# Inverse roots of q and k: shifted bits and three Newton steps on VectorE in place of a power on GpSimd

### Which function is being tuned?

```python
def _rmsnorm(t, w):                 # t: (8, heads 16, 1024, 16), float32
    eps = jnp.finfo(t.dtype).eps
    return t * jax.lax.rsqrt(jnp.mean(t * t, axis=-1, keepdims=True) + eps) * w

xn = _layernorm(x)                  # x: (8, 1024, 256)
q = _rmsnorm(heads(xn @ wq + bq), qn_w)
k = _rmsnorm(heads(xn @ wk + bk), kn_w)
...                                 # scores, mask of a window of 64, softmax, values, wo
out = x + attention + experts       # experts: top 2 of 8, gelu(c @ W1) @ W2, scattered back
```

### What does the change do?

The mean, the power and their steps leave POOL; DVE computes half the mean, a first value of the inverse root from the shifted bits of it, and three Newton steps, each of three small instructions on 128x32 elements. Each but the last waits for the one before it by a semaphore (`step`). POOL then waits for `rms_ready` in place of `ss_ready`. `inverse_root` follows `square_sums` in DVE's order in the loop and in the tail.

```diff
+    ROOT_BITS = float(0x5F3759DF - (1 << 22) - (1 << 31))
...
-            def rms_norm(t, base):
+            def rms_norm(t):
                 pool.wait_ge(s["qk_biased"], t + 1)
                 nc.gpsimd.tensor_tensor(sq, qkb[:, :], qkb[:, :], ALU.mult).then_inc(s["sq_ready"], 1)
-                wait("ss_ready", t + 1)
-                step(nc.gpsimd.tensor_scalar(rms[:, :], ss[:, :], 1.0 / DH, RMS_EPS, ALU.mult, ALU.add), base)
-                step(nc.gpsimd.tensor_tensor(rms[:, :], rms[:, :], minus_half[:, :].to_broadcast([P, 2 * H]),
-                                             ALU.pow), base)
+                pool.wait_ge(s["rms_ready"], t + 1)
                 pool.wait_ge(s["qw_ready"], t + 1)
...
             def square_sums(t):
                 dve.wait_ge(s["sq_ready"], t + 1)
-                V.tensor_reduce(ss[:, :], sq.rearrange("p (h d) -> p h d", d=DH), AX.X,
-                                ALU.add).then_inc(s["ss_ready"], 1)
+                step(V.tensor_reduce(ss[:, :], sq.rearrange("p (h d) -> p h d", d=DH), AX.X, ALU.add), cur[0])
...
+            def inverse_root(t):
+                y, y_bits = rms[:, :], rms[:, :].bitcast(I32)
+                step(V.tensor_scalar(half_ms[:, :], ss[:, :], 0.5 / DH, 0.5 * RMS_EPS, ALU.mult, ALU.add), cur[0])
+                step(V.tensor_scalar(y_bits, half_ms[:, :].bitcast(I32), 1, None, ALU.logical_shift_right), cur[0])
+                step(V.tensor_scalar(y_bits, y_bits, -1.0, ROOT_BITS, ALU.mult, ALU.add), cur[0])
+                for k in range(3):
+                    step(V.tensor_tensor(root_t[:, :], half_ms[:, :], y, ALU.mult), cur[0])
+                    step(V.tensor_tensor(root_t[:, :], root_t[:, :], y, ALU.mult), cur[0])
+                    last = V.scalar_tensor_tensor(y, root_t[:, :], 1.5, y, ALU.subtract, ALU.mult)
+                    if k < 2:
+                        step(last, cur[0])
+                last.then_inc(s["rms_ready"], 1)
...
                 rows_lo(i + 1)
                 square_sums(i + 1)
+                inverse_root(i + 1)
                 expert_evicted(i)
                 weights_low(i)
...
                 if t + 1 < NT:
                     square_sums(t + 1)
+                    inverse_root(t + 1)
                 for g in gs[2:4]:
                     combine(g)
```

More of the change, by code:

```diff
@@ L100, in attention_and_experts @@
         rms = sb("rms", [P, 2 * H])
+        half_ms = sb("half_ms", [P, 2 * H])
+        root_t = sb("root_t", [P, 2 * H])
         qz = sb("qz", [P, DC, 2, 2, WIN])
@@ L202, in attention_and_experts @@
             sel_ready prefix_ps ends_ready ends_ps ends_built ends_mm perm_built perm_scaled perm_mm order_ready xn_written
-            gap_ready gap_exp wtop_ready xs_ready xT_ps xT_ready qk_ps qk_biased sq_ready ss_ready qw_ready
+            rms_ready gap_ready gap_exp wtop_ready xs_ready xT_ps xT_ready qk_ps qk_biased sq_ready qw_ready
             qkn_ready v_ps v_ready qkT_ps khalo_ready q_kept k_kept s_ps max_ready
@@ L448, in _ @@
             gather(0, base0)
-            rms_norm(0, base0)
+            rms_norm(0)
             wait("gT_ps", 1)
             gather(1, base0)
-            base0 += 4
+            base0 += 2
             def expert_rows(u):
@@ L476, in turn @@
                 keys_and_x(i)
-                rms_norm(i + 1, base)
+                rms_norm(i + 1)
                 stage(i + 2)
@@ L484, in _ @@
             with pool.Fori(1, MIXED) as i:
-                turn(i, base0 + i * 3)
-            base0 += MIXED * 3
+                turn(i, base0 + i)
+            base0 += MIXED
             steps[0] = 0
@@ L507, in _ @@
                 if t + 1 < NT:
-                    rms_norm(t + 1, base0)
+                    rms_norm(t + 1)
                 for g in gs[4:]:
@@ L846, in _ @@
             rows_lo(0)
+            inverse_root(0)
             dve.wait_ge(s["gap_exp"], 1)
@@ L859, in _ @@
             base += steps[0]
-            PER = 1 + 1 + 1 + 1
+            PER = 1 + 1 + 1 + 1 + 12
             def maxima(t):
```

### What did one profiled run look like?

How to read it: one execution, slowest core, us unless ns; L and a number is a source line. 1 busy time by engine, 2 the same in 40 slices (tenths; PEclk the granted TensorE clock), 3 DMA queues, 4 the chain that set the end, 5 groups by cost and what they waited for, 6 DMA issues and landing times.

```text
span 1585.4 us, 39918 instructions
## 1 busy us (share of the span) xinstructions
PE 1436.9 (91%) x14096; PEld 1308.8 (83%) x14096; DVE 1147.2 (72%) x1959; ACT 1068.4 (67%) x3246; POOL 1003.9 (63%) x956
## 2 busy tenths in 40 slices
PE   6767999999999999999999999999999999987443
PEld 5746998899988999899989998999989988987332
DVE  6685777777787777877787778777777787732677
ACT  4535776777777777777777777777877777732543
POOL 6305666766666666677767666767667667642674
PEclk9857999999999999999999999999999999989576
DMA  9501111100121112111111111111101021111666
GB/s 308 184 0 44 34 33 60 61 29 27 33 79 33 33 33 62 57 33 33 53 50 33 33 60 60 33 33 55 57 30 30 30 86 34 33 31 45 202 218 208
DMA packets 68560, 102.71 MB, mean 65 GB/s; under 512 B 7592, under 2 KB 50096, under 8 KB 68528
## 3 DMA queue, kind: packets, MB, share of 16 engines
q1 hardware_dynamic: 56240, 68.72, 13.3%
q0 software_dynamic: 12288, 33.57, 7.1%
HBM read 68.71 MB, written 33.55 MB: 65 GB/s over the span
## 4 chain that ended last, share of the span: by engine, by line
PE 64%; DVE 11%; issue 9%; DMA 5%; POOL 5%; ACT 4%; DVEq 0%; SPq 0%; POOLq 0%; ACTq 0%
PE ffn_ps L1153 17%; PE hidden_ps L1102 17%; PE attn_ps L1002 9%; PE scores_ps L1160 5%; DMA xy<-normed_rows,toks 3%; PE attn_ps L1178 3%; PE scores_ps L1139 3%; ACT scratch L600 2%; DVE nmax L863 2%; PE hidden_ps L1065 2%; PE hidden_ps L1088 2%; PE scores_ps L1167 1%; DVE raw L959 1%; POOL expert_rows L458 1%; PE scores_ps L1094 1%
## 5 line engine op out<-in xcount | busy, mean ns | idle before, releaser
L600 ACT ACTIVATE scratch<-scores_ps,nmax 128x128 f32<-128x128 f32 x1024 | 358.2, 405 | 14.3 <-DVE nmax L863 14.2
L423 POOL TENSOR_TENSOR rms<-rms,minus_half 128x32 f32<-128x32 f32 x64 | 349.7, 5463 | 5.4 <-POOL rms L422 0.2
L1102 PE MATMUL hidden_ps<-gTh,w1h 128*128 128x256 f32 x1024 | 308.9, 302 | 1.5 <-issue 1.5
L1153 PE MATMUL ffn_ps<-w2h,hh 128*128 128x256 f32 x1024 | 291.9, 285 | 1.8 <-DVE w2l L787 1.8
L1102 PE MATMUL hidden_ps<-gTl,w1h 128*128 128x256 f32 x1024 | 286.7, 280 | 0.0
L1102 PE MATMUL hidden_ps<-gTh,w1l 128*128 128x256 f32 x1024 | 286.5, 280 | 0.0
L1153 PE MATMUL ffn_ps<-w2h,hl 128*128 128x256 f32 x1024 | 285.8, 279 | 0.0
L1153 PE MATMUL ffn_ps<-w2l,hh 128*128 128x256 f32 x1024 | 285.6, 279 | 0.0
L576 ACT ACTIVATE hf<-hidden_ps 128x512 f32<-128x512 f32 x256 | 153.0, 597 | 156.3 <-PE hidden_ps L1102 149.4
L600 ACT ACTIVATION_READ_ACCUMULATOR scratch<-scores_ps,nmax 128x1 f32 x1024 | 251.1, 245 | 0.0
L1102 PEld LDWEIGHTS hidden_ps<-gTh,w1h 128*128 128x128 f32 x1024 | 193.6, 189 | 13.7 <-issue 13.7
(11 more groups left out here) (184 smaller groups left out, 3290.8 us busy)
## 6 DMA issues: line engine op xcount, KB each, us to landing
raw<-in_L_ffn_W_dram SPq DMA_DIRECT2D x32, 512.0 KB, 4.3
xn_all<-in_L_attn_x_dram SPq DMA_DIRECT2D x16, 512.0 KB, 8.7
normed_rows<-xn_all SPq DMA_DIRECT2D x16, 512.0 KB, 6.2
xres<-in_L_attn_x_dram SPq DMA_DIRECT2D x64, 128.0 KB
side<-expert_rows SPq DMA_DIRECT2D x16, 512.0 KB, 4.7
out_dram<-raw SPq DMA_DIRECT2D x32, 256.0 KB, 2.4
hf<-expert_rows SPq DMA_DIRECT2D x8, 512.0 KB, 4.4
xy<-expert_rows SPq DMA_DIRECT2D x8, 512.0 KB, 4.6
```

What stands on the lines that cost most here:

```text
L423: step(nc.gpsimd.tensor_tensor(rms[:, :], rms[:, :], minus_half[:, :].to_broadcast([P, 2 * H]), ALU.pow), base)
L600: ex = nc.scalar.activation(e_sb[:, u, :], S[:, jj, ag * P:(ag + 1) * P], ACT.Exp, bias=nmax[:, u:u + 1], accum_out=lsum[:, u:u + 1])
L1102: return MM(HB[:, q % 2, (f % 2) * UNIT:(f % 2 + 1) * UNIT], (w1h, w1l, w1h)[k][:, c, f * P:(f + 1) * P], (gTh, gTh, gTl)[k][:, c, :], sta ...
L1153: last = MM(FM[:, n * D:(n + 1) * D], h[:, c, rows], w[:, c, :], start=(c == 0 and k == 0), stop=(c == FCH - 1 and k == 2))
```

### How fast was the old version?

| | us |
|---|---|
| time, median of 3 runs (lowest to highest) | 1586.74 (1581.65 to 1587.46) |
| the profiled execution: time | 1587.16 |
| its span in the trace | 1585.4 |
| PE matmul busy | 1436.9 (91%) |
| DVE busy | 1147.2 (72%) |
| ACT busy | 1068.4 (67%) |
| POOL busy | 1003.9 (63%) |
| power on POOL, line 423, 64 times 5463 ns | 349.7 |

### What was expected?

The prediction took TensorE (PE) to set the loop's pace, at 90% or more busy in nearly every slice. It summed 18 + 7 - 10 - 5 = 10 us of loss to 1597 us, range 1568 to 1622 us.

### Did it help?

The kernel now needs 1.8% more time.

The kernel got slower: a median of 1614.28 us (1612.65 to 1615.99, 4 runs) beside 1585.96 us before, a ratio of 1.0177 with a 95% interval of 1.0151 to 1.0203. That is 28 us more, where 10 us had been forecast. The span of the profiled execution is 1614.3 us.

The account below looks back on a forecast made before the run.

Parts of the forecast that it names:

- the power on GpSimd was hardly waited for: In the loop: TensorE waited for the gathered expert rows behind the power only 8.6 us in 1100 us, in 14 turns.
- taking it away gives some 10 us: In the loop: taking the power off GpSimd can win some 10 us over the 60 turns.
- twelve dependent instructions cost 2.9 to 3.2 us: On VectorE, ahead of the expert product's eviction: twelve small instructions of 0.24 to 0.27 us add 2.9 to 3.2 us a turn.
- a plain turn stalls TensorE by 0.3 us, 18 us in all: In each loop turn: eviction about 1 us later, less 0.63 us slack, stalls TensorE about 0.3 us; 60 turns, 18 us.
- the turns with the split lose about 1 us more each, 7 us: In 7 turns splitting weights ahead of the eviction, VectorE has no idle time: about 1 us more each, 7 us.
- the tail wins 5 us: In the tail: of TensorE's 11.1 us wait for the copy of x behind the power, 5 us is won.

### Why the forecast had the right sign and a third of the size

The main cause of the slowdown is the turn that splits the weights of the next expert. It comes 7 times in 60, and VectorE, the engine that took over the root, has no idle time in it ahead of the eviction of the expert product and the inverse sums. With the power put back on GpSimd in these 7 turns alone the kernel took 1595.4 us in place of 1614.3: 19 of the 28 us. The other large part is the tail: with the power back on GpSimd in its three norms alone the kernel took 1604.5 us, 10 us less. With both, it took 1588.8 us, level with before (ratio 1.0011, interval 0.9999 to 1.0024).

Point by point:

- That the power on GpSimd was hardly waited for, and that taking it away gives some 10 us: right in kind. Between 200 and 1300 us TensorE's 8.6 us of waits for the gathered rows went to none, and the seven turns ahead of the split, which had most of them, became 7.0 us shorter.
- That twelve dependent instructions cost 2.9 to 3.2 us: a little high. They took 0.17 to 0.19 us each, began 0.20 to 0.23 us apart, and were 2.6 us together.
- That a plain turn stalls TensorE by 0.3 us, 18 us in all: this step failed, because the price was some 0.4 us too high and a short idle time of 0.18 us in front of the first copy was left out. Counted from the start of the turn's maxima, the eviction came 0.4 us later and not 1 us; the inverse sums ended only 0.4 us later than before, and 0.24 us of that came from their own two copies, which now took 0.85 us in place of 0.61. Of a slack of 0.63 us, 0.28 us was left. The 37 plain turns together grew by 3.6 us.
- That the turns with the split lose about 1 us more each, 7 us: this is the term that was mis-sized, and it decides the result. Taking away the idle time of 2.1 us moves the inverse sums by as much, not by 1 us: by the forecast's own figures, a root of 2.9 to 3.2 us less a slack of 0.63 us, such a turn had to stall by 2.3 to 2.6 us, where it put 1.3 us. With no idle time in front of the eviction the whole root counts: the inverse sums ended 2.8 us later, counted from the start of the turn's maxima, 0.6 us of it had been slack, and TensorE stood still for 2.06 us. Behind such a pause the granted clock was 0.50, the lower of the two levels of 1.2 and 2.4 GHz, for some 3.4 us in six of the seven turns. The turns grew by 20.0 us together, 2.9 us each, of which some 2.1 us is the pause and the rest the clock: with the power put back in the tail alone, four of these seven turns kept the clock at 1.00 behind the same pause and took 26.2 us, 2.1 us more than before the change. The Trainium skill, in TensorE: Matmul & The Clock Gate, Part 1, gives these two levels as idle and busy states and says that the clock goes to the lower one for lack of activity; the trace agrees in those six turns, with 1.00 ahead of the pause and 0.50 behind it, while in the seventh, and in those four, it stayed at 1.00 behind a pause of the same length. With one Newton step in these turns in place of three, the pause was 0.71 us, the clock stayed at 1.00, and the kernel took 1601.2 us.
- The turns behind the split were not in the sum at all. Six of the seven had been short, 19.3 us; now they take 20.2 us, as the inverse sums end 1.6 us later in them and TensorE waits 0.8 us for them. The seven grew by 5.2 us together.
- That the tail wins 5 us: this step had the wrong sign. The wait for the copy of x did fall from 11.1 to 3.9 us, but a wait for the inverse sums came, 16.1 us where there had been none, because in the tail VectorE also has the combining products in front of the copies that TensorE waits for.

The tail's products were also slower beside the work that GpSimd now did at the same time: a pair of them, 0.88 us beside the power, took 2.88 us beside GpSimd's additions. The Trainium skill, in SBUF — State Buffer, section SBUF: two separate sides, says that a VectorE instruction with two inputs in SBUF and a GpSimd instruction that reads SBUF exclude each other for the whole of an instruction, in place of sharing. The trace agrees so far as that pair lasted as long as the two additions beside it, 2.84 us. It does not agree for the power, which also reads SBUF: the pair of 0.88 us ran inside the 5.56 us of one power and was not held up. No run here took the additions away, so that they are the cause is not shown.

### What carries over to other kernels?

When work moves to an engine with idle time, look for the turns in which that engine has none where the new work goes in: here 7 turns of 60 and a tail gave nearly all of a loss that the mean idle time of a turn had hidden. Price each kind of turn by itself, the one behind a crowded turn included. A pause of the engine that sets the pace can cost more than its length, since the clock may fall behind it.

### What did the runs show of the hardware?

- The power of 128x32 elements took 5.46 us on GpSimd; on VectorE twelve instructions for the same values took 2.6 us, most of it a cost that does not grow with the elements, an estimate from 0.19 us for 32 elements a row and 0.42 us for 256.
- TensorE's granted clock fell to 0.50 behind a pause of 2.06 to 2.09 us in six of seven turns of the changed kernel, and in only three of the same seven, with the same pauses, when the power was back in the tail. It did not fall in any of the seven with a pause of 0.71 to 0.74 us.
- The inverse sums' two copies of 64x256, which the change does not touch, took 0.61 us beside the power and 0.85 us in a plain turn after the change, where GpSimd had begun the issue of the scatter 0.28 us ahead of them. In three turns of the kernel before that met GpSimd's product instead they took 1.42 to 1.44 us. That the neighbour is the cause is read from these rows; no run changed it alone.
